# Causal self-attention: two heads at a time, scores in two row halves and value products in two column halves of the array

**Trace summary.** One profiled execution on the slowest core, in us unless ns is written; L12 is line 12 of the kernel. 1 busy time (PEld: TensorE's weight loads), 2 busy tenths in 40 slices (PEclk: granted clock), 3 DMA queues, 4 the chain that ended last, 5 costly groups with the idle time before them and its releaser, 6 DMA issues. The chain is left out here.

```text
span 3004.9 us, 56843 instructions
## 1 busy us (share of the span) xinstructions
PE 2921.0 (97%) x22849; PEld 1363.9 (45%) x22849; DVE 2060.7 (69%) x2574; ACT 1837.6 (61%) x3004; POOL 44.9 (1%) x46
## 2 busy tenths in 40 slices
PE   6899999999999999999999999999999969999999
PEld 3444444444444444444444444444444424444444
DVE  7377777777777777777777777777777775456641
ACT  4376666666666666677666666666666654443640
POOL 1000000000000000000000000000000000000110
PEclk9999999999999999999999999999999999999999
DMA  4110000000000000111000000010000004101640
GB/s 168 64 50 29 28 28 28 32 38 28 28 28 28 28 28 29 43 64 64 28 28 28 28 28 28 31 39 28 28 28 28 15 8 145 39 1 57 231 147 29
DMA packets 29565, 139.21 MB, mean 46 GB/s; under 512 B 3488, under 2 KB 3488, under 8 KB 21280
## 3 DMA queue, kind: packets, MB, share of 16 engines
q1 hardware_dynamic: 29472, 137.92, 13.3%
HBM read 135.81 MB, written 2.10 MB: 46 GB/s over the span
## 5 line engine op out<-in xcount | busy, mean ns | idle before, releaser
L1194 PE MATMUL ps<-arena 128*128 128x256 f16 (+1 forms) x11264 | 1874.5, 322 | 24.5 <-DVE arena L1016 10.7
L969 ACT ACTIVATE arena<-ps,arena 128x512 f32<-128x512 f32 x2048 | 1241.0, 689 | 458.9 <-PE ps L1337 446.5
L1194 PEld LDWEIGHTS ps<-arena 128*128 128x128 f16 x11264 | 1062.7, 98 | 978.9 <-issue 366.7
L1163 DVE TENSOR_TENSOR arena<-arena 128x2048 f32<-128x2048 f32 x504 | 1154.0, 2290 | 302.2 <-ACT arena L969 302.1
L1248 PE MATMUL ps<-arena 128*32 128x512 f32 x4096 | 545.5, 605 | 2.3 <-DVE rden L1129 1.4
L1337 PE MATMUL ps<-arena 32*128 32x512 f16 x6144 | 422.8, 378 | 13.1 <-ACT arena L969 13.1
L1122 DVE TENSOR_TENSOR arena<-ps,arena 128x512 f32<-128x512 f32 x248 | 171.4, 691 | 195.7 <-PE ps L1248 195.6
L1337 PEld LDWEIGHTS ps<-arena 32*128 32x128 f16 x6144 | 112.8, 92 | 238.8 <-issue 158.5
L864 ACT ACTIVATE arena<-ps 128x512 f32<-128x512 f32 x128 | 76.4, 597 | 194.1 <-PE ps L1194 194.1
L1248 PEld LDWEIGHTS ps<-arena 128*32 128x32 f32 x4096 | 80.6, 107 | 219.9 <-issue 191.9
L1051 DVE SCALAR_TENSOR_TENSOR arena<-ps,arena 128x512 f16<-128x512 f32 x128 | 87.9, 687 | 107.3 <-ACT arena L880 107.3
(11 more groups left out here) (86 smaller groups left out, 855.5 us busy)
## 6 DMA issues: line engine op xcount, KB each, us to landing
arena<-in_ctx_t SPq DMA_DIRECT2D x64, 1024.0 KB, 4.8
arena<-in_wqkv_t SPq DMA_DIRECT2D x24, 512.0 KB, 4.2
arena<-in_wg_t SPq DMA_DIRECT2D x22, 512.0 KB, 3.5
arena<-in_wu_t SPq DMA_DIRECT2D x22, 512.0 KB, 4.7
arena<-in_wd_t SPq DMA_DIRECT2D x22, 512.0 KB, 4.9
arena<-in_wkv_t SPq DMA_DIRECT2D x16, 512.0 KB, 6.1
arena<-in_wq_t SPq DMA_DIRECT2D x8, 512.0 KB, 10.4
arena<-in_wproj_t SPq DMA_DIRECT2D x8, 512.0 KB, 3.5
```

Of the source, the lines that this page charges most:

```text
L969: nc.scalar.activation(probs[u % 2][:, j], ps[:, SCORES + j, :], ACT.Exp, scale=rs_key[b][:, t, head:head + 1]).then_inc(probs_ready, 1)
L1163: ins = nc.vector.tensor_tensor(acc, acc, p_flat, ALU.add)
L1194: return nc.tensor.matmul(dst, left[a](d), right[b_](d), start=(i == 0), stop=last_item)
```

**Starting point.**

| | before |
|---|---|
| median of three runs | 3008.1 us |
| profiled execution | 3006.69 us |
| its span | 3004.9 us |
| TensorE busy | 2921.0 us (97%) |
| VectorE busy | 2060.7 us (69%) |
| ScalarE busy | 1837.6 us (61%) |
| TensorE's granted clock, mean | 0.994 of full speed |
| first scores of self-attention | at 2570.5 us |
| first product of the output projection | at 2720.64 us |

**Reference program.**

```python
def _L0_attn_ref(x, Wqkv, Wproj):          # N_HEAD = 16, HEAD_DIM = 64
    B, S, E = x.shape                      # 1, 512, 1024
    qkv = x @ Wqkv.T
    q, k, v = jnp.split(qkv, 3, axis=2)    # each to (B, 16, S, 64)
    ...
    scores = jnp.einsum('bhqd,bhkd->bhqk', q, k) / jnp.sqrt(jnp.float32(HEAD_DIM))
    causal = jnp.tril(jnp.ones((S, S), dtype=bool))
    scores = jnp.where(causal[None, None, :, :], scores, -jnp.inf)
    weights = jax.nn.softmax(scores, axis=-1)
    out = jnp.einsum('bhqk,bhkd->bhqd', weights, v)
    out = out.transpose(0, 2, 1, 3).reshape(B, S, E)
    return out @ Wproj.T

x = x + _L0_xattn_ref(_layernorm(x, axis=-1), ctx_2048, ...)
x = x + _L0_attn_ref(_layernorm(x, axis=-1), L0_attn_Wqkv, L0_attn_Wproj)
x = x + _L0_ffn_ref(_layernorm(x, axis=-1), ...)
```

**Patch.** The loop goes over 32 steps instead of 64 units: one pair of heads and one block of queries each. In a step the two heads' scores are issued one after the other, in rows 0 to 63 and 64 to 127, into two banks; banks 0 to 3 hold two steps. VectorE and ScalarE work through both heads of a step before they signal or go on, but for the exponentials, divisions and turned weights, which are counted by head. The weights of head j are turned in bank WORK + j, always the same one, two steps after the scores. The value products of both heads alternate between column halves of bank 4, block by block. The query projection moves to bank 5, in 10, 4, 10 and 0 items over the four steps of a pair.

```diff
--- before.py
+++ after.py
@@ -102,8 +102,8 @@
         q2T = region(96, 16).rearrange("p (c n) -> p c n", n=N)
         k2T = region(144, 16).rearrange("p (c n) -> p c n", n=N)
         v2 = region(198, 16).rearrange("p (t c) -> p t c", c=D)
-        sa_p = [region(136 + 2 * b, 2) for b in range(4)]
-        sa_pT = [region(32 + 8 * b, 8).rearrange("p (k n) -> p k n", n=N) for b in range(2)]
+        sa_p = [[region(128 + 4 * b + 2 * j, 2) for j in range(2)] for b in range(4)]
+        sa_pT = [region(32 + 8 * j, 8).rearrange("p (k n) -> p k n", n=N) for j in range(2)]
         sa_out = pair(48, 16, N)
         mask = region(164, 2)
         sa_max, sa_neg, sa_sum, sa_inv = [region(160 + 0.25 * k, 0.25) for k in range(4)]
@@ -329,10 +329,15 @@
 
 
         SA_FIRST = 2 * DC + 1
-        SA_BANKS = 3
-        Q_PER_UNIT = 4
-        SA_UNITS = H2 * TT
-        SA_LAG = 3
+        PAIRS = H2 // 2
+        SA_STEPS = PAIRS * TT
+        SA_LAG = 2
+        SA_OUT, SA_Q = 4, 5
+        Q_ITEMS = (0, 10, 14, 24, 24)
+
+        def sa_bank(k, j):
+
+            return 2 * (k % 2) + j
 
 
         f_jobs = [(m, j) for j in range(4) for m in ("gate", "up")]
@@ -441,27 +446,31 @@
                     split_w(W_SA + DC + 2 * n + 1)
                 elif n < 2 * DC:
                     split_w(W_PROJ + n - DC)
-            for k in range(SA_UNITS + 9):
-                if k < SA_UNITS:
-                    L = (k % TT + 1) * P
+            for k in range(SA_STEPS + SA_LAG + 2):
+                i, t = divmod(k, TT)
+                if k < SA_STEPS:
+                    L = (t + 1) * P
+                    if t == TT - 1 and i + 1 < PAIRS:
+                        projection_out(SA_FIRST + i, SA_Q)
                     act.wait_ge(sa_masked, k + 1)
-                    at_least(act, sa_turned, k - 3)
-                    nc.scalar.activation(sa_p[k % 4][:, 0:L], ps[:, k % SA_BANKS, 0:L], ACT.Exp, bias=sa_neg[:, k:k + 1],
-                                         scale=DH2 ** -0.5, accum_out=sa_sum[:, k:k + 1]).then_inc(sa_exp, 1)
-                    if k % 8 == 24 // Q_PER_UNIT and k // 8 + 1 < DC:
-                        projection_out(2 * DC + 1 + k // 8, SA_BANKS)
+                    at_least(act, sa_turned, 2 * (k - 3))
+                    for j in range(2):
+                        nc.scalar.activation(sa_p[k % 4][j][:, 0:L], ps[:, sa_bank(k, j), 0:L], ACT.Exp,
+                                             bias=sa_neg[:, 2 * k + j:2 * k + j + 1], scale=DH2 ** -0.5,
+                                             accum_out=sa_sum[:, 2 * k + j:2 * k + j + 1]).then_inc(sa_exp, 1)
                 m = k - SA_LAG
-                if 0 <= m < SA_UNITS:
-                    h, t = divmod(m, TT)
-                    act.wait_ge(sa_turned, m + 1)
-                    at_least(act, sa_pv, h - 1)
-                    nc.scalar.activation(sa_pT[h % 2][:, 0:t + 1, t * P:(t + 1) * P],
-                                         ps[:, WORK + m % 2, 0:(t + 1) * P].rearrange("p (k n) -> p k n", n=P),
-                                         ACT.Copy).then_inc(sa_turned_out, 1)
-                if k >= 16 and k % 8 == 0 or k == SA_UNITS + 8:
-                    i = k // 8 - 2
-                    act.wait_ge(sa_pv, 2 * i + 2)
-                    nc.scalar.activation(sa_out[0][:, i], ps[:, OUTS + i % 2, :], ACT.Copy,
+                if 0 <= m < SA_STEPS:
+                    i, t = divmod(m, TT)
+                    at_least(act, sa_pv, i)
+                    for j in range(2):
+                        act.wait_ge(sa_turned, 2 * m + j + 1)
+                        nc.scalar.activation(sa_pT[j][:, 0:t + 1, t * P:(t + 1) * P],
+                                             ps[:, WORK + j, 0:(t + 1) * P].rearrange("p (k n) -> p k n", n=P),
+                                             ACT.Copy).then_inc(sa_turned_out, 1)
+                i, t = divmod(m - 1, TT)
+                if m >= 1 and t == TT - 1:
+                    act.wait_ge(sa_pv, i + 1)
+                    nc.scalar.activation(sa_out[0][:, i], ps[:, SA_OUT, :], ACT.Copy,
                                          scale=ACT_SCALE).then_inc(sa_out_hi, 1)
 
             def f_high(n, way):
@@ -531,26 +540,31 @@
                 else:
                     split_w(W_PROJ + n - DC)
             dve.wait_ge(mask_ready, 2)
-            for k in range(SA_UNITS + 9):
-                if k < SA_UNITS:
+            for k in range(SA_STEPS + SA_LAG + 2):
+                if k < SA_STEPS:
                     L = (k % TT + 1) * P
-                    s_ = ps[:, k % SA_BANKS, 0:L]
                     dve.wait_ge(sa_scores, k + 1)
-                    step(nc.vector.tensor_tensor_reduce(out=s_, in0=s_, in1=mask[:, 4 * P - L:4 * P], scale=1.0, scalar=-3e38,
-                                                        op0=ALU.add, op1=ALU.max, accum_out=sa_max[:, k:k + 1]))
-                    nc.vector.tensor_scalar(sa_neg[:, k:k + 1], sa_max[:, k:k + 1], -(DH2 ** -0.5), None, ALU.mult)\
-                        .then_inc(sa_masked, 1)
-                if 1 <= k <= SA_UNITS:
-                    m = k - 1
+                    for j in range(2):
+                        s_ = ps[:, sa_bank(k, j), 0:L]
+                        maxed = nc.vector.tensor_tensor_reduce(out=s_, in0=s_, in1=mask[:, 4 * P - L:4 * P], scale=1.0,
+                                                               scalar=-3e38, op0=ALU.add, op1=ALU.max,
+                                                               accum_out=sa_max[:, 2 * k + j:2 * k + j + 1])
+                    step(maxed)
+                    nc.vector.tensor_scalar(sa_neg[:, 2 * k:2 * k + 2], sa_max[:, 2 * k:2 * k + 2], -(DH2 ** -0.5), None,
+                                            ALU.mult).then_inc(sa_masked, 1)
+                m = k - 1
+                if 0 <= m < SA_STEPS:
                     L = (m % TT + 1) * P
-                    dve.wait_ge(sa_exp, m + 1)
-                    step(nc.vector.reciprocal(sa_inv[:, m:m + 1], sa_sum[:, m:m + 1]))
-                    nc.vector.tensor_scalar(sa_p[m % 4][:, 0:L], sa_p[m % 4][:, 0:L], sa_inv[:, m:m + 1], None,
-                                            ALU.mult).then_inc(sa_norm, 1)
-                if k >= 16 and k % 8 == 0 or k == SA_UNITS + 8:
-                    i = k // 8 - 2
+                    dve.wait_ge(sa_exp, 2 * m + 2)
+                    step(nc.vector.reciprocal(sa_inv[:, 2 * m:2 * m + 2], sa_sum[:, 2 * m:2 * m + 2]))
+                    for j in range(2):
+                        p_ = sa_p[m % 4][j][:, 0:L]
+                        nc.vector.tensor_scalar(p_, p_, sa_inv[:, 2 * m + j:2 * m + j + 1], None,
+                                                ALU.mult).then_inc(sa_norm, 1)
+                i, t = divmod(k - SA_LAG - 1, TT)
+                if i >= 0 and t == TT - 1:
                     dve.wait_ge(sa_out_hi, i + 1)
-                    nc.vector.scalar_tensor_tensor(sa_out[1][:, i], ps[:, OUTS + i % 2, :], ACT_SCALE, sa_out[0][:, i],
+                    nc.vector.scalar_tensor_tensor(sa_out[1][:, i], ps[:, SA_OUT, :], ACT_SCALE, sa_out[0][:, i],
                                                    ALU.mult, ALU.subtract).then_inc(sa_out_split, 1)
 
             def f_check(n):
@@ -660,41 +674,43 @@
                 if n % 2 == 0 and n // 2 + 1 < TT:
                     transpose_tokens(n // 2 + 1, FRONT_LN2, norm_b, 1)
 
-            for k in range(SA_UNITS + SA_LAG + 3):
-                if k < SA_UNITS:
-                    h, t = divmod(k, TT)
-                    if k % 8 == 0:
-                        pe.wait_ge(work_out, W1 + SA_FIRST + k // 8)
-                    at_least(pe, sa_exp, k - SA_BANKS + 1)
-                    rows = slice(64 * (h % 2), 64 * (h % 2) + 64)
-                    nc.tensor.matmul(ps[:, k % SA_BANKS, 0:(t + 1) * P], q2T[rows, h // 2, t * P:(t + 1) * P],
-                                     k2T[rows, h // 2, 0:(t + 1) * P], start=True, stop=True).then_inc(sa_scores, 1)
-                    if k // 8 + 1 < DC:
-                        for i in range(k % 8 * Q_PER_UNIT, min(3 * DC, (k % 8 + 1) * Q_PER_UNIT)):
-                            projection_item(SA_FIRST + k // 8, i, SA_BANKS)
+            for k in range(SA_STEPS + SA_LAG):
+                i, t = divmod(k, TT)
+                if k < SA_STEPS:
+                    if t == 0:
+                        pe.wait_ge(work_out, W1 + SA_FIRST + i)
+                    at_least(pe, sa_exp, 2 * (k - 1))
+                    for j in range(2):
+                        rows = slice(64 * j, 64 * j + 64)
+                        last = nc.tensor.matmul(ps[:, sa_bank(k, j), 0:(t + 1) * P], q2T[rows, i, t * P:(t + 1) * P],
+                                                k2T[rows, i, 0:(t + 1) * P], start=True, stop=True)
+                    last.then_inc(sa_scores, 1)
                 m = k - SA_LAG
-                if 0 <= m < SA_UNITS:
-                    t = m % TT
```

(35 more changed lines are left out.)

**Outcome.** The edit hardly moved the run time (+0.32%).

The changed kernel took 3017.45 us (median of 8 runs, 3015.72 to 3018.79) against 3008.02 us for the kernel before (8 runs, 3005.36 to 3009.41): a ratio of 1.0032, with a 95% interval of 1.0021 to 1.0043. That is 9.4 us slower.

A forecast was written before the change was run, and what follows sets the result against it. TensorE was taken to bound the stage, busy for 146.2 of 150 us. Over eight pairs, 40 us of waits less 32 saved gave near +8, so 3016 us, 8 in 10 between 3001 and 3026.

The forecast's parts named there:

- That TensorE bounds the stage and pairing cuts its work: Stage of 150 us: TensorE, busy for 146.2, bounds it, against VectorE 79.2 and ScalarE 71.0; the change cuts TensorE's work.
- That pairing saves 40% of some 75 us, 4 us per pair: Scores and value products, some 75 us together: two abreast save 40%, about 30 us, 4 per pair of heads.
- That TensorE idles 2.7 us before the turning, 0.9 more for the output's split and 1.5 before the value products, 5.1 in all: After the widest scores and before value products: TensorE waits on ScalarE's copies and VectorE's split, 5.1 us per pair.
- That the last pair and the drain are worse by a few us: End of the stage: the last pair, without projection items to fill, and the drain lose a few us more.
- eight equal pairs: Sum over the stage's eight pairs: 40 us of waits less 32 saved, near +8.
- The strongest way to the other side: Pairs overlap fully, 2 us of waits per pair, 16 to 20 us gained, 2990; faster by over 0.2% had chance 0.19.

**Why the prediction was right.**

The forecast was 3016 us, slower by 8; it came to 3017.45, slower by 9.4. The main cause: the changed order puts ScalarE's copy of turned weights behind the exponentials of a later step, with one PSUM bank per head to copy from, so TensorE waits 3.2 and 1.3 us in a pair of heads mid-stage, and after the first of these gaps it runs at half clock for some 5 us. With that copy moved ahead of the exponentials, and nothing else changed, the kernel took 2978.9 us: 38.6 us less than the changed kernel and 28.4 less than the one before.

The terms, one by one, per pair of heads in the middle of the stage:

- That TensorE bounds the stage and pairing cuts its work: right. It was busy for 146.2 of 150 us before and for 122.2 of 162 after. With the value products alone paired in the old loop the kernel took 2993.6 us, 13.6 less than before, and a pair took 16.73 us instead of 19.02.
- That pairing saves 40% of some 75 us, 4 us per pair: too small in both. Both kinds of product halved. Sixteen value products took 2.37 us, as eight did before, and four of the widest scores 1.13 us, as two did (1.12). Scores started 0.42, 0.63, 0.84 and 1.06 us ahead of the next work for each head, 2.9 us for four widths; with 2.3 for the value products that is 5.2 us saved per pair, half of 84 us over the stage. The weight loads in line cost nothing visible.
- That TensorE idles 2.7 us before the turning, 0.9 more for the output's split and 1.5 before the value products, 5.1 in all: the mechanism was the one seen, the size near. The rows gave 3.21 + 1.31 = 4.5 us. The split of the output held the maskings up by about half of what was said: the scores were ready at about 2638.6 and the masking began at 2639.08, when the split was done.
- Left out: the clock. The forecast had TensorE at full speed after the idle time, since no stretch of the stage before showed less. After the 3.2 us gap the turning of six blocks took 1.34 us instead of 0.71, and ten projection items 4.21 instead of 2.25: 2.6 us per pair. With 14 unused products put into that gap the turning started just as late, yet the kernel took 3003.6 us, 13.9 less, and a pair took 17.89 us instead of 20.48. Without the clock's fall the waits would have eaten most of the saving, but not all: this kernel was 3.6 us faster than the one before, though at its end the clock still fell.
- That the last pair and the drain are worse by a few us: right, and larger than that. The last two intervals between value products of pairs took 34.1 us (2693.18 to 2727.28) against 25.9 before (2690.89 to 2716.77), 8.2 us more, and the way from the last value products to the output projection 1.3 more (5.2 against 3.9). The five intervals before them lost 6.4 us together (101.5 against 95.1), and the first value products of a whole pair came 4.1 us earlier than before (2591.67 against 2595.75); what part the shorter way of two steps from scores to turning has in that is not shown. 8.2 + 1.3 + 6.4 - 4.1 gives the 11.8 us by which the stage grew.

So the sum came out near the mark by luck, because errors cancelled: 5.2 us were saved where 4 were forecast, and 4.5 + 2.6 = 7.1 were given back where 5.1 were. The net per pair was +1.45 us (20.48 - 19.02) against +1.1 forecast. The rest, 5.2 + 1.45 - 7.1 = -0.45 us, comes mainly from shorter groups of turnings (3.3 us of a pair before with a small pause, 2.5 now at full clock), less some 0.3 that the projection items take more. At the two ends a second pair of errors cancelled: the forecast took eight equal pairs and left its few us for the last one out of the sum, while in fact the end lost 9.5 us and the start won 4.1.

The strongest way to the other side was that the pairs overlap fully and that VectorE and ScalarE work through a pair more tightly and leave 2 us of waits, with 2990 us. The overlap was full; the waits became short only with the copy moved, 1.4 us per pair and 2978.9 us. That needed another order of the program, which the change did not have. The capacity of the two engines was not the obstacle: they were busy for 8.3 and 8.2 us of a pair's 20.5.

What stays open: how much of the 3.2 us belongs to the single bank per head and how much to the order of the copies. A version with two banks per head in the changed order was not tried, as all eight banks are in use. And with value products of one head issued wholly before the other's, and both heads' scores one after another in the same rows, the kernel took 3041.6 us, 24.1 more than the changed one. That is 3.0 us per pair: 2.1 for the scores and 1.6 for the value products, less 0.7 of a shorter gap. So of the 5.2 us saved, 3.7 are what running abreast is worth beyond this order of issue; the rest is scores issued with nothing between them (0.8) and value products that overlapped even so (0.7). The clock blurs this sum: of the first seven gaps ahead of the turning, 2.50 us each, one was followed by full clock and six by half clock for at least part of the work, and how much of the 24 us that makes was not separated.

The Trainium skill, "TensorEngine Tiling (Array Packing)", section "Theoretical Speedup", gives up to 2 times for a dimension of 64; the trace agrees, with 16 products in the 2.37 us of 8. Its section "PSUM Bottleneck" warns that faster products do not empty PSUM faster; here too the wait was for a copy out of PSUM, though for its place in the order and not for ScalarE's capacity.

**What to carry to other kernels.**

When products are made to run abreast, follow one bank round its loop first: who empties it, and what stands before that copy in the same engine's program. A copy of an older step belongs ahead of the work on a newer one, so that it can use the time in which the engine waits anyway; here moving it there turned 9 us of loss into 28 us of gain. And price a new idle stretch of TensorE at more than its length: look at the granted clock behind it.

**What the hardware showed.**

- One idle stretch of 3.2 us, in a stage in which TensorE was otherwise busy, brought the granted clock from 1.00 to 0.50, and it stayed there for about 5 us of full work. The wait of 1.3 us in the same loop, after which the value products still ran in 2.37 us, did not. The moment of the fall varied: after the first gap (2.73 us, up to 2583) the turning took 1.50 us and the ten items 3.42, so that full clock came back among them, and after the second (3.21 us, up to 2602) the turning still took 0.87 before the items took 4.01. With gaps of 2.50 us, in the kernel with nothing abreast, one of seven left the clock up (turning 0.88, items 2.32) and six did not.
- Float32 products abreast reached the full factor of two in both directions, with pairs of two recorded matmuls each issued in turn. Even with all eight of one head ahead of all eight of the other the sixteen took 3.93 us, not 4.7: the second head's first product started at 2663.72, while three of the first head's eight recorded matmuls were still to start, the last of them at 2664.25. So the order of issue alone did not keep the two column halves apart.
